# Spreading the second layer's matmuls, the table look-up and the compares of a DLRM/CIN kernel differently over an eight-period cycle

### What is the reference?

```python
e = jnp.stack([tbl_0[ids[:, 0]], ..., tbl_38[ids[:, 38]]], axis=1)      # (2048, 39, 16)
x = e
outs = []
for W in (W0, W1):                                                      # (128, 39*39), (128, 128*39)
    last = x.shape[1]
    inter = (x[:, :, None, :] * e[:, None, :, :]).reshape(B, last * F, D)
    x = jnp.einsum('bid,hi->bhd', inter, W)
    outs.append(x.sum(axis=-1))
z = jnp.concatenate(outs, axis=-1)                                      # out0, out1: (2048, 256)
h = jnp.concatenate([z, dense_ctx], axis=1)
h = jnp.maximum(h @ W_top1 + b_top1, 0.0)
h = jnp.maximum(h @ W_top2 + b_top2, 0.0)
y = h @ W_top3
```

### What was edited?

`out1`'s 78 fields of a pair were spread as six periods of 13 fields (p6, p7, p0, p1, p2, p3). They now go over seven: 15 in p5, 3 in p6, 4 in p7, 17 in p0, 15 in p1, 15 in p2 and 9 in p3. L1 stays in p4, L2 in p6 and L3 in p7. The look-up moves from p2 and p6 to p3 and p7, on all engines; the load of the next tile's ids for it (`load_idb`) moves with it and stands just ahead of `put_fields`. The eight compares of a look-up stood as four in p0 and four in p1 (and p4, p5); they now stand as 3, 2 and 3 in p0, p1, p2 (and p4, p5, p6). The instructions are the same ones; their order on each engine differs.

```diff
-COMPARE_AT = {(0, 0): 0, (0, 1): 1, (0, 3): 2, (0, 4): 3, (1, 0): 4, (1, 1): 5, (1, 3): 6, (1, 4): 7}
-
-OUT1 = {(6, 0): (0, 0, 6), (6, 1): (0, 6, 13), (7, 0): (0, 13, 19), (7, 1): (0, 19, 26), (8, 0): (0, 26, 32), (8, 1): (0, 32, F),
-        (9, 0): (1, 0, 6), (9, 1): (1, 6, 13), (10, 0): (1, 13, 19), (10, 1): (1, 19, 26), (11, 0): (1, 26, 32), (11, 1): (1, 32, F)}
+COMPARE_AT = {(0, 2): 0, (0, 3): 1, (0, 5): 2, (1, 0): 3, (1, 4): 4, (2, 0): 5, (2, 2): 6, (2, 4): 7}
+LOOK_AT = 3
+
+OUT1 = {(5, 1): (0, 0, 15), (6, 1): (0, 15, 18), (7, 0): (0, 18, 20), (7, 1): (0, 20, 22), (8, 0): (0, 22, 30), (8, 1): (0, 30, F),
+        (9, 0): (1, 0, 7), (9, 1): (1, 7, 15), (10, 0): (1, 15, 22), (10, 1): (1, 22, 30), (11, 0): (1, 30, 35), (11, 1): (1, 35, F)}
...
                 if there and k % HB == 0:
                     load_ops(it, k // HB)
-                there, t = ahead(it, p, 2)
-                if there and (not isinstance(it, int) or it * PAIR + t + 1 < TILES):
-                    load_idb(it, t + 1, 0)
-                there, t = ahead(it, p, 3)
+                there, t = ahead(it, p, LOOK_AT)
                 if there:
+                    if not isinstance(it, int) or it * PAIR + t + 1 < TILES:
+                        load_idb(it, t + 1, 0)
                     put_fields(it, t)
...
-                    look, t = ahead(it, p, 2)
+                    look, t = ahead(it, p, LOOK_AT)
                     if look and c == 3:
                         keep_looked(it, t, 0)
...
-                look, t = ahead(it, p, 2)
+                look, t = ahead(it, p, LOOK_AT)
                 if look:
                     look_up(it, t, 0)
```

### What did one profiled run look like?

The page is one execution under the profiler, slowest core; times in us unless marked ns, Lnnn a source line. Parts: engine busy times, 40 slices in busy tenths (PEclk is TensorE's granted clock), DMA queues, the critical chain, the costliest instruction groups (busy, mean ns, idle before and its releaser), DMA issues.

```text
span 803.5 us, 16758 instructions
## 1 busy us (share of the span) xinstructions
PE 691.7 (86%) x5568; PEld 586.9 (73%) x5568; DVE 638.0 (79%) x1061; ACT 540.7 (67%) x1163; POOL 516.4 (64%) x488
## 2 busy tenths in 40 slices
PE   1305856999899998999899998999899999999897
PEld 1304645888788886888688887888688878888786
DVE  4619779798978999698978899798978897888800
ACT  3014756776867787577867786777767786788742
POOL 6777777777777777777777777777777781000000
PEclk9999978999999999999999999999999999999999
DMA  7289979577859787596959696687949695864000
GB/s 179 47 135 242 168 206 134 127 136 175 131 135 161 161 157 161 117 146 140 141 126 152 148 169 150 144 146 154 146 115 156 136 154 118 156 142 132 1 5 1
DMA packets 209048, 109.46 MB, mean 136 GB/s; under 512 B 175596, under 2 KB 185001, under 8 KB 208886
## 3 DMA queue, kind: packets, MB, share of 16 engines
q1 hardware_dynamic: 193170, 104.52, 62.8%
q0 software_dynamic: 15488, 4.00, 7.3%
q10 hardware_dynamic: 356, 0.52, 0.3%
HBM read 99.00 MB, written 9.97 MB: 136 GB/s over the span
## 4 chain that ended last, share of the span: by engine, by line
PE 49%; POOL 15%; DVE 14%; issue 11%; ACT 5%; DMA 3%; SPq 1%; DVEq 0%; ACTq 0%; POOLq 0%
POOL emb L418 15%; PE acc L786 11%; DVE lo L607 7%; PE px L739 7%; PE px L740 6%; PE mid L767 6%; PE px L741 6%; PE acc L803 3%; DVE onehot L575 3%; PE acc L814 3%; ACT hi L432 2%; DVE ring L602 2%; PE mid L749 2%; PE px L734 2%; PE mid L754 1%
## 5 line engine op out<-in xcount | busy, mean ns | idle before, releaser
L418 POOL DMA_INDIRECT emb<-in_tbl,idx x484 | 516.2, 1067 | 150.2 <-issue 146.1
L432 ACT ACTIVATE hi<-ring 128x512 fp32r<-128x512 f32 x384 | 232.0, 605 | 144.7 <-DVE ring L602 79.7
L607 DVE TENSOR_TENSOR lo<-ring,hi 128x512 fp32r<-128x512 f32 x384 | 262.4, 683 | 64.1 <-ACT hi L432 63.2
L602 DVE TENSOR_TENSOR ring<-ops 128x512 f32<-128x512 f32 x384 | 269.2, 701 | 43.8 <-DMA ops<-eT 25.9
L739 PE MATMUL px<-hi,w0h 128*128 128x512 f32 x384 | 164.2, 428 | 2.3 <-DVE lo L607 2.3
L786 PE MATMUL acc<-gram,w1T 128*128 128x128 f32 x1248 | 158.4, 278 | 0.0
L786 PEld LDWEIGHTS acc<-gram,w1T 128*128 128x128 f32 x1248 | 149.5, 191 | 11.2 <-issue 7.7
L740 PE MATMUL px<-hi,w0l 128*128 128x512 f32 x384 | 157.0, 409 | 0.0
L741 PE MATMUL px<-lo,w0h 128*128 128x512 f32 x384 | 155.4, 405 | 0.0
L432 ACT ACTIVATE gram<-mid 128x960 f32<-128x960 f32 (+1 forms) x128 | 83.4, 711 | 43.0 <-PE mid L767 43.0
L767 PE MATMUL mid<-diag,xT 64*128 64x160 f32 x1024 | 88.1, 311 | 26.2 <-ACT diag L505 20.7
(11 more groups left out here) (67 smaller groups left out, 604.8 us busy)
## 6 DMA issues: line engine op xcount, KB each, us to landing
ops<-eT SPq DMA_DIRECT2D x465, 156.0 KB
emb<-in_tbl,idx POOLq DMA_INDIRECT x484, 5.8
ops<-eT SPq DMA_DIRECT2D x155, 44.0 KB
eT<-emb SPq DMA_DIRECT2D x14, 312.0 KB
eT<-emb SPq DMA_DIRECT2D x14, 296.0 KB
idb<-in_idsT SPq DMA_DIRECT2D x16, 256.0 KB
w1T<-in_W1T SPq DMA_DIRECT2D x1, 2496.0 KB
ops<-eT SPq DMA_DIRECT2D x24, 78.0 KB
```

What stands on the lines that cost most here:

```text
L418: pool.indirect_dma_start(out=emb[:, n, f, :], out_offset=None, in_=tables[f], in_offset=bass.IndirectOffsetOnAxis(ap=idx[:, n, f:f + 1], ...
L432: return act.activation(dst, src, ACT.Copy)
L602: dve.tensor_tensor(ring[c % RING][:, :], ops[:, b, n, columns(k)], ops[:, b, m, columns(k)], ALU.mult).then_inc(product, 1)
L607: dve.tensor_tensor(lo[:, c, :], ring[c % RING][:, :], hi[:, c, :].bitcast(F32), ALU.subtract).then_inc(lo_ready, 1)
```

### How fast was the old version?

| what | us |
|---|---|
| median of 3 runs (lowest to highest) | 804.41 (802.98 to 805.16) |
| the profiled execution: its time / its span | 805.3 / 803.5 |
| PE busy / PEld busy | 691.7 / 586.9 |
| DVE (VectorE) busy | 638.0 |
| ACT (ScalarE) busy | 540.7 |
| POOL (GpSimd) busy, 484 gathers | 516.4 |
| six cycles of 8 periods between 244.84 and 777.00 | 88.66 to 88.73 each |

### What was predicted before the run?

TensorE was taken to bound the steady cycle, with GpSimd's gathers a near second bound. From 804.4 us, 28 saved over seven cycles, plus 1 for four fields and 3 for gathers, gave 780 us, likely 771 to 797.

### What happened to the run time?

Change in run time: +1.8%.

| | us |
|---|---|
| changed kernel, median (lowest to highest of 4 runs) | 819.62 (817.24 to 831.94) |
| kernel before, median (4 runs beside it) | 804.65 (802.98 to 805.16) |
| ratio, 95% interval | 1.018 (1.0149 to 1.0211) |
| span of the profiled execution, before / after | 803.5 / 815.4 |

What follows compares the result with a forecast made beforehand.

Steps and rivals of the forecast that it cites:

- keeps a steadier lead: In p6, taking out 10 fields and the look-up was to keep VectorE steadily ahead; no separate size given.
- The way to a slower kernel: Look-up a period later delays puts and operands; VectorE stands still about 2.5 us for each of 13 tiles: 808 us, slower 0.07.
- the balance: Around p5: 15 fields, about 3.8 us, go where TensorE waited, easing p6; about 4 us gained per cycle.
- TensorE-bound cycle: Steady cycle: without 3.9 us lacking PE work and at most 1.7 us of clock, about 83.5 us.
- The term for the gathers: GpSimd gathers until 666.9 us, so blocks can come only some 20 us earlier; 3 us taken off the gain.
- 28 us for seven cycles: p5 comes seven times from period 13 on, at 4 us gained each: 28 us.
- four more fields: Behind the last block stand four more fields, adding 1 us.

### Why was the prediction wrong?

**The main cause.** The changed kernel took 818.76 us (median of three runs), 14 us more than before and not 24 us less as forecast, because a load of 256 KB of ids, `idb`, was moved on the SyncE queue from p2 to p3, behind the 20 operand loads of that period. With that load alone put back the kernel took 783.02 us, 35.7 us less, and the idle time of VectorE that the ids' arrival ends fell from 35.8 to 3.2 us; all else of the change was kept. With that load alone moved in the old kernel, the time rose from 803.9 to 908.6 us (one run).

**How the load's place in the queue stops the kernel.** The SyncE queue works through its list in order. At p3 and p7 it first waits for an operand buffer to come free, and then needs 8 us to issue 20 loads. What frees the buffer last in both turns of the cycle that was followed is TensorE's transposes. In the changed kernel's chain of waits the transposes end at 429.2 us, the ids are issued at 437.46 us and land 8.14 us later, VectorE compares at 445.72 us, and TensorE's p1 begins at 448.57 us. VectorE had been ready 3.62 us earlier, so the load had been issued only 4.6 us before VectorE was ready for it, and VectorE stood still:

```profile
445.72 0.49 DVE L575 TENSOR_SCALAR onehot<-idb,c 125x1024 bf16<-125x1024 f16 x1 [3.62 <-DMA idb<-in_idsT]
```

With the load ahead of the operand loads it was issued at 448.28 us for a compare at 464.49 us, 16.2 us in hand where landing had taken 8. The waits came on 12 of the 14 tiles from the third on, 32.4 us together between 90 and 780 us. They aren't absorbed, because the loop starts and ends at TensorE: a slower VectorE delays TensorE's transposes, and these delay the next ids. Of the issuing side the Trainium skill says, in "DMA: Bandwidth & Descriptors", section "Anatomy of one DMA — SWDGE (gpsimd) path": DMA engines don't wait on semaphores, the wait is on the issuing sequencer before dispatch. That section describes DMAs issued by GpSimd; applied to the SyncE queue, it makes a load behind a waiting one start no earlier than that one. This trace agrees: the queue stood until the transposes ended at 429.2 us, and the ids were issued 0.04 us after the last operand load.

**The step that failed: VectorE "keeps a steadier lead".** The prediction reasoned that the change adds and removes no instruction and only evens out TensorE's periods, so that VectorE keeps a steadier lead over it. It costed the moved work, summed 804.4 - 28 + 1 + 3 = 780 us, and gave no term to VectorE waiting for its ids; it never asked what the compares read and when that arrives. That term, put at nothing, measured 35.7 us. The diff showed two moves against each other: the first compare of a tile went only from place 0 to place 2 of its period, some 3 us, while the load that feeds it went back a period and behind 8 us of issues and a wait for TensorE. In the trace of the kernel before, the load (SyncE queue) was issued 21.4 us ahead of the first compare (VectorE), and that number wasn't read:

```profile
360.55 0.43 SPq L304 DMA_DIRECT2D idb<-in_idsT  x1
...
381.94 0.48 DVE L575 TENSOR_SCALAR onehot<-idb,c 125x1024 bf16<-125x1024 f16 x1
```

**The way to a slower kernel was named wrongly.** The prediction's strongest rival had the kernel at 808 us, because a look-up one period later would delay the put of its result and the operands behind it. VectorE's idle time that operands ended was 25.9 us before and 27.5 us after, so this wasn't it. The price it set, 2.5 us of standing still for each of 13 tiles, is close to the 2.7 us for each of 12 waits (32.4 / 12) that was measured, but for another input, so the likeness is a coincidence. By its own terms it also doesn't give 808 us: 780 + 13 x 2.5 is 812.5 us.

**What held: the balance.** The prediction held that TensorE waits and loses clock around p5, the period without `out1`, that filling it brings about 4 us per cycle, and that a TensorE-bound cycle would be near 83.5 us (its own terms, 88.7 - 3.9 - 1.7, give 83.1). With the ids load put back the cycle fell from 88.69 to 84.70 us, 4.0 us; its time without TensorE work fell from 3.9 to 1.85 us and the granted clock rose from 0.98 to 1.00. The whole kernel then took 783.0 us. The portions of `out1` alone brought the old kernel to 785.2 us. But p5 need not be filled for most of the gain of a cycle: with `out1` in its six even portions and only the look-up and the compares moved, a steady cycle took 85.90 us at a granted clock of 1.00, and the kernel 791.9 us.

**What of that the change gave away.** In the cycle of the changed kernel that was followed, the period behind the ids wait of p4 lost the clock again: p5 took 14.60 us at a granted clock of 0.88, against 11.80 us at a granted clock of 1.00 with the load put back. TensorE had been idle 2.76 us in it, waiting for ScalarE's diag, and its correlation then ran 2.51 us instead of 1.36:

```profile
499.58 2.51 PE L767 MATMUL mid<-diag,xT 64*128 64x160 f32 x16 [2.76 <-ACT diag L505]
```

It isn't so in every cycle: in the next two, with correlations of p5 at 589.82 and 678.21 us, they ran 1.36 us, and p5 took 13.1 us.

**The term for the gathers was not needed, and others were mis-sized.** 3 us were added to the time because GpSimd's gathers would bind, the prediction taking their end, at 666.9 us, as nearly fixed. With the load put back the last gather began at 641.8 us instead of 665.9, the last put was issued at 671.99 us instead of 692.94, and GpSimd waited only 4.0 us in all for its index loads between 90 and 760 us. Of the 28 us for seven cycles, the first six gave 23.4 us (533.0 to 509.6 us), close to the 24 forecast. The last cycle with all that stands behind it gave 1.0 us (111.5 to 110.5), where one cycle's 4 us less 1 us for four more fields had been forecast. And the first cycle, which the prediction left at its old time, took 96.7 us instead of 93.5: its p3, where the look-up now stands, took 21.5 us where it had taken 16.9. There the compares stand behind a product for whose operands VectorE waits, and TensorE's look-up waits for the compares; first VectorE, then TensorE, in the kernel with the load put back:

```profile
103.15 0.70 DVE L603 TENSOR_TENSOR ring<-ops 128x512 f32<-128x512 f32 x1 [7.41 <-DMA ops<-eT]
```

```profile
104.29 2.74 PE L715 MATMUL mid<-tparts,onehot 125*128 125x48 bf16 x64 [5.66 <-DVE onehot L576]
```

VectorE waited 6.16 us for operands at this place before the change too, but the look-up stood ahead of it. That the look-up's new place is what makes the first cycle longer was not tried by itself.

### What carries over to other kernels?

When work is moved in a pipeline of in-order engines, follow each moved instruction to what it reads, and follow the load of that to its place in the issuing queue: note how long before its use it is issued, and what stands ahead of it there. Here 21 us in hand became 4.6, landing took 8, and the cost was 35.7 us, more than the 21 us that the rest of the change brought. A load whose own conditions are met early belongs ahead of one that waits for a busy engine. If a trace shows an engine idle until a DMA that had no such line before, put that load back alone before judging the rest of the change.

### What was not expected of the hardware?

Issuing 20 operand loads took SyncE 7.9 to 8.2 us, 0.4 us each, as long as the ids behind them then took to land (8.14 us). A run of issues on one queue is time that has to be counted. How much of those 8.14 us is the ids' own transfer and how much is the operand loads still under way (the DMA share of p0 was 1.10) wasn't separated.

The moved load cost more than the waiting that it caused directly. In the old schedule the time rose by 104.7 us for 85.3 us more of VectorE's waits for ids. Between 90 and 760 us TensorE's waits for VectorE's square rose from 14.3 to 48.7 us, and those of L1 for VectorE's low part of `z1` from 0.6 to 46.7 us. The granted clock fell with them, from 0.97 to 0.92 over the span, so slower matmuls can account for at least part of the rest; how much wasn't separated.
